# Lookups over 128 rows, a folded variance sum, and a later start of the next gathers in a conditioned MLP kernel

## The diff under test

The selection `rows` and the three tables get 128 rows in place of 96; the added quad is zero, set once at the start. The sum of squares is folded once: VectorE adds the upper 64 partitions to the lower 64; the high part of the folded sum goes to the lower half of one tile and the rest to its upper half, so that one matmul over 128 rows replaces two. GpSimd waits for the transposing transfer of the group's fourth h tile before it issues the next gathers, and takes the next reciprocal root (`rstd_x`) after three of them. The first three t lookups of the next group stand one unit of the second layer later, and some small operations change places on VectorE and ScalarE.

```diff
-        rows = sb("rows", [TROWS, GROUP], F32R)
-        tab = {n: sb(f"tab_{n}", [TROWS, D], F32R) for n in "tsb"}
+        rows = sb("rows", [P, GROUP], F32R)
+        tab = {n: sb(f"tab_{n}", [P, D], F32R) for n in "tsb"}
...
             nc.gpsimd.memset(half[:], -0.5).then_inc(half_set, 1)
             pool.wait_ge(half_set, 1)
+            nc.gpsimd.memset(tmp["b"][TROWS:P, 0:2, :], 0.0).then_inc(quad_zero, 1)
+            pool.wait_ge(quad_zero, 1)
...
                 gather_gc(f - 1)
                 rstd_a(f - 1)
                 if more:
-                    rstd_x(f)
+                    pool.wait_ge(halves_turned[TPG - 1], 16 * i)
                     gather_gb(f)
                     gather_gb(f + 1)
                     gather_gc(f)
+                    rstd_x(f)
                     gather_gb(f + 2)
...
             def split_sum(i):
-                act.wait_ge(sq_added, 3 * i + 3)
-                nc.scalar.activation(sum_r[:, 0, :], sq0[:], ACT.Copy).then_inc(sum_hi, 1)
+                act.wait_ge(sq_folded, i + 1)
+                nc.scalar.activation(sum_r[0:HALF, 0, :], sq0[0:HALF, :], ACT.Copy).then_inc(sum_hi, 1)
...
+            act.wait_ge(quad_zero, 1)
+            nc.scalar.activation(rows[TROWS:P, :], tab_raw["t"][TROWS:P, :], ACT.Copy).then_inc(quad_set, 1)
...
+            nc.scalar.activation(tab["b"][TROWS:P, :], tab_raw["s"][TROWS:P, :], ACT.Copy).then_inc(quad_set, 1)
...
                 u_out(i, 0)
                 if more:
-                    split_t(n, 0)
                     gate(n * TPG + 2)
                 u_out(i, 1)
                 if more:
+                    split_t(n, 0)
                     part_halves(n * TPG + 2)
+                u_out(i, 2)
+                if more:
                     split_t(n, 1)
-                u_out(i, 2)
...
+            def fold_sum(i):
+                dve.wait_ge(sq_added, 3 * i + 3)
+                nc.vector.tensor_tensor(sq0[0:HALF, :], sq0[0:HALF, :], sq0[HALF:P, :], ALU.add).then_inc(sq_folded, 1)
+                dve.wait_ge(sq_folded, i + 1)
+
             def low_sum(i):
                 dve.wait_ge(sum_hi, i + 1)
-                nc.vector.tensor_tensor(sum_r[:, 1, :], sq0[:], sum_r[:, 0, :].bitcast(F32), ALU.subtract).then_inc(sum_lo, 1)
...
+                nc.vector.tensor_tensor(sum_r[HALF:P, 0, :], sq0[0:HALF, :], sum_r[0:HALF, 0, :].bitcast(F32), ALU.subtract).then_inc(sum_lo, 1)
...
+            def find_root(i, between):
                 dve.wait_ge(var_read, i + 1)
-                inverse_root(sq[2], root[:], sq0[:], chain, root_ready)
+                begin_root(sq[2], root[:], sq0[:])
+                between()
+                end_root(sq[2], root[:], sq0[:]).then_inc(root_ready, 1)
...
                 low_t(i, 2)
                 add_square(i - 1, 3)
+                fold_sum(i - 1)
                 make_t(i, 3)
...
-                find_root(i - 1)
-                if i > 1:
-                    low_h(i, 3)
+                find_root(i - 1, lambda: low_h(i, 3))
...
                 low_hid(i, 2)
+                low_hid(i, 3)
                 if more:
                     pick_rows(n)
-                low_hid(i, 3)
-                if more:
                     low_rows(n)
...
-                pe.matmul(bank, vmat[:, 0:1].to_broadcast([P, P]), sum_r[:, 0, :], start=True, stop=False)
-                pe.matmul(bank, vmat[:, 0:1].to_broadcast([P, P]), sum_r[:, 1, :], start=False, stop=True).then_inc(turn_filled, 1)
+                pe.matmul(bank, vmat[:, 0:1].to_broadcast([P, P]), sum_r[:, 0, :], start=True, stop=True).then_inc(turn_filled, 1)
...
                 for o in range(C):
                     unit_u(i, o)
-                    if more and o < 3:
-                        gain("t", n, o)
+                    if more and o > 0:
+                        gain("t", n, o - 1)
```

More of the change, by code:

```diff
@@ L25 @@
 TROWS = 3 * QUAD
+HALF = P // 2
 EPS = 1e-5
@@ L118, in build @@
         b2_in, row_raw = ug[:, 2, :], ug[:, 3, 0:3 * C * QUAD]
-        tab_raw = {"t": tmp["b"][0:TROWS, 0, :], "s": tmp["b"][0:TROWS, 1, :]}
+        tab_raw = {"t": tmp["b"][:, 0, :], "s": tmp["b"][:, 1, :]}
         aff_raw, gc_stage = early_hi["l1"][:, 0:2, :], {1: early_hi["l1"][:, 2, :], 2: early_hi["l1"][:, 3, :]}
@@ L151, in build @@
         aw_max, aw_exp, aw_ready = sem("aw_max"), sem("aw_exp"), sem("aw_ready")
-        half_set, stat_set, vmat_set, vmat_ready = sem("half_set"), sem("stat_set"), sem("vmat_set"), sem("vmat_ready")
+        half_set, vmat_set, vmat_ready = sem("half_set"), sem("vmat_set"), sem("vmat_ready")
+        quad_zero, quad_set = sem("quad_zero"), sem("quad_set")
         tab_hi, tab_ready = {n: sem(f"tab_hi_{n}") for n in "ts"}, {n: sem(f"tab_ready_{n}") for n in "tsb"}
@@ L160, in build @@
             sem(n) for n in ("batch_copied", "bias_ready", "low_copied", "dsum_copied"))
-        style_ready, l1_sq, dco_in, dco_ready = (
-            sem(n) for n in ("style_ready", "l1_sq", "dco_in", "dco_ready"))
+        style_ready, l1_sq, dco_in = (sem(n) for n in ("style_ready", "l1_sq", "dco_in"))
         wr_scaled, wx_sum, w2_mean, b2_ready = (
@@ L176, in build @@
         v_done, rows_hi, rows_ready, b_used = sem("v_done"), sem("rows_hi"), sem("rows_ready"), sem("b_used")
-        sq_added, sum_hi, sum_lo, var_read, root_step, root_ready = (
-            sem(n) for n in ("sq_added", "sum_hi", "sum_lo", "var_read", "root_step", "root_ready"))
+        sq_added, sq_folded, sum_hi, sum_lo, var_read, root_ready = (
+            sem(n) for n in ("sq_added", "sq_folded", "sum_hi", "sum_lo", "var_read", "root_ready"))
         t_raw, t_hi, t_lo, t_used = sem("t_raw"), sem("t_hi"), sem("t_lo"), sem("t_used")
@@ L335, in _ @@
                 load_xT(0, c)
-            put("tab_s", tab_raw["s"], tab_src[1])
+            put("tab_s", tab_raw["s"][0:TROWS, :], tab_src[1])
             put_part("s", 5, 0)
@@ L555, in split_rows @@
                 after(act, b_used, i)
-                nc.scalar.activation(rows[:], sel_in[:].bitcast(F32), ACT.Copy).then_inc(rows_hi, 1)
+                nc.scalar.activation(rows[0:TROWS, :], sel_in[:].bitcast(F32), ACT.Copy).then_inc(rows_hi, 1)
             def hidden(i, o):
@@ L607, in _ @@
             put("aw", soft[:, 0, :], aw.rearrange("(a k) -> a k", a=1).to_broadcast([P, 6]))
-            put("tab_t", tab_raw["t"], tab_src[0])
+            put("tab_t", tab_raw["t"][0:TROWS, :], tab_src[0])
             act.dma_start(raw_w["t"][:, 0, :], int_w1[D:D + P, :]).then_inc(w_loaded["t"][0], 16)
@@ L895, in inverse_root @@
[L895 to L911, removed]
+                nc.vector.tensor_tensor(sum_r[HALF:P, 0, :], sq0[0:HALF, :], sum_r[0:HALF, 0, :].bitcast(F32), ALU.subtract).then_inc(sum_lo, 1)
+            def begin_root(v, y, h):
+                link(nc.vector.tensor_scalar(y.bitcast(I32), v.bitcast(I32), -0.5, MAGIC, ALU.mult, ALU.add))
+                link(nc.vector.tensor_tensor(h, y, y, ALU.mult))
+                link(nc.vector.tensor_tensor(h, v, h, ALU.mult))
+                link(nc.vector.scalar_tensor_tensor(out=h, in0=h, scalar=-10.0 / 3.0, in1=h, op0=ALU.add, op1=ALU.mult))
@@ new lines, in end_root @@
+            def end_root(v, y, h):
+                link(nc.vector.scalar_tensor_tensor(out=y, in0=h, scalar=5.0, in1=y, op0=ALU.add, op1=ALU.mult))
+                link(nc.vector.tensor_tensor(h, y, y, ALU.mult))
+                link(nc.vector.scalar_tensor_tensor(out=h, in0=h, scalar=-27.0 / 1024.0, in1=v, op0=ALU.mult, op1=ALU.mult))
+                return nc.vector.scalar_tensor_tensor(out=y, in0=h, scalar=9.0 / 16.0, in1=y, op0=ALU.add, op1=ALU.mult)
+            def find_root(i, between):
@@ L1128, in _ @@
                     dve.wait_ge(dco_in, 1)
-                    inverse_root(small[:, 1], dcoef[:], small[:, 0], link, dco_ready)
-                    dve.wait_ge(dco_ready, 1)
+                    begin_root(small[:, 1], dcoef[:], small[:, 0])
+                    link(end_root(small[:, 1], dcoef[:], small[:, 0]))
                     low_h(i, 2)
@@ L1133, in _ @@
                     x_moment(f)
-                if i == 1:
-                    low_h(i, 3)
-                find_root(i - 1)
-                if i > 1:
-                    low_h(i, 3)
+                find_root(i - 1, lambda: low_h(i, 3))
                 all_x1(i - 1)
@@ L1221, in gain @@
                     pe.wait_ge(tab_ready[which], 1)
+                    pe.wait_ge(quad_set, 1)
                 pe.matmul(bank, tab[which][:, c * P:(c + 1) * P], rows[:], start=True, stop=True).then_inc(turn_filled, 1)
@@ L1268, in first_offsets @@
                 pe.wait_ge(tab_ready["b"], 1)
+                pe.wait_ge(quad_set, 2)
                 for o in range(C):
```

## The program it belongs to

```python
def _ln(x, g, b):
    m = jnp.mean(x, axis=-1, keepdims=True)
    v = jnp.mean((x - m) ** 2, axis=-1, keepdims=True)
    return (x - m) * jax.lax.rsqrt(v + EPS) * g + b

def _mlp_ln(s, W1, b1, W2, b2, g, b):
    h = jax.nn.silu(s @ W1 + b1) @ W2 + b2
    return _ln(h, g, b)

# x: (8, 1024, 512); 8192 tokens of 512 features
h = _ln(x, pw_g[pathway_ids], pw_b[pathway_ids])          # 500 rows to choose from
h = _ln(h, cp_g[compartment_ids], cp_b[compartment_ids])  # 5 rows
t = _ln(x, tm_g[time_steps], tm_b[time_steps])            # 5 rows
m = x + _mlp_ln(memory_state, ...)[:, None, :]
n = x + _mlp_ln(noise_state, ...)[:, None, :]
r = x + _mlp_ln(resource_state, ...)[:, None, :]
s = _ln(x, ms_g[scale_type], ms_b[scale_type])            # 3 rows
w = jax.nn.softmax(aw)
cat = jnp.concatenate([w[0]*h, w[1]*t, w[2]*m, w[3]*n, w[4]*r, w[5]*s], axis=-1)
x = x + _mlp_ln(cat, int_W1, int_b1, int_W2, int_b2, int_g, int_be)
# then a modulated 512 x 512 layer with a residual
y = jnp.einsum('blc,oc->blo', x * styles[:, None, :], weight) * dcoefs[:, None, :]
out = x + jnp.clip(y + bias, -CLAMP, CLAMP)
```

## Where the time went without the edit

| | before |
|---|---|
| median time | 1160.05 us |
| profiled execution, its own time | 1159.39 us |
| span in the trace | 1157.6 us |
| TensorE busy | 1137.3 us (98%), 5036 matmuls |
| VectorE busy | 933.6 us (81%) |
| ScalarE busy | 676.0 us (58%) |
| GpSimd busy | 238.0 us (21%) |
| mean DMA rate | 117 GB/s |
| granted TensorE clock | 0.999 |

### Its profile

One profiled execution on the slowest core, in us unless ns is written; L12 is line 12 of the kernel. 1 busy time (PEld: TensorE's weight loads), 2 busy tenths in 40 slices (PEclk: granted clock), 3 DMA queues, 4 the chain that ended last, 5 costly groups with the idle time before them and its releaser, 6 DMA issues.

```text
span 1157.6 us, 14923 instructions
## 1 busy us (share of the span) xinstructions
PE 1137.3 (98%) x5036; PEld 925.2 (80%) x5036; DVE 933.6 (81%) x1752; ACT 676.0 (58%) x970; POOL 238.0 (21%) x268
## 2 busy tenths in 40 slices
PE   5999999999999999999999999999999999999998
PEld 4667888888888888888888888888888888888886
DVE  6898978879698787969879697896969879697836
ACT  3647475574746557375574746557375574747553
POOL 3441222213122211212212122220212212022000
PEclk9999999999999999999999999999999999999999
DMA  9953262333425233352423425333352424425001
GB/s 327 352 180 72 84 178 82 123 76 119 125 82 164 75 110 102 91 162 82 130 69 128 117 82 164 88 112 88 101 152 82 137 65 134 111 82 158 13 1 73
DMA packets 115372, 135.23 MB, mean 117 GB/s; under 512 B 69824, under 2 KB 70208, under 8 KB 115200
## 3 DMA queue, kind: packets, MB, share of 16 engines
q1 hardware_dynamic: 99872, 83.32, 25.6%
q0 software_dynamic: 14336, 50.34, 13.7%
q10 hardware_dynamic: 1088, 0.62, 0.2%
HBM read 101.74 MB, written 16.78 MB: 102 GB/s over the span
## 4 chain that ended last, share of the span: by engine, by line
PE 86%; DVE 9%; ACT 2%; issue 1%; DMA 1%; POOL 1%; SPq 0%; DVEq 0%; POOLq 0%; ACTq 0%
PE pre L1243 13%; PE pre L1247 13%; PE pre L1250 13%; PE uy L1301 5%; PE uy L1302 5%; PE uy L1304 5%; PE uy L1314 4%; PE uy L1317 4%; PE pre L1283 4%; PE uy L1315 4%; PE pre L1282 4%; PE pre L1281 4%; PE turn L1222 3%; PE pre L1264 1%; DMA ug<-x_in 1%
## 5 line engine op out<-in xcount | busy, mean ns | idle before, releaser
L435 POOL TENSOR_TENSOR ra<-vea,half 128x1 f32<-128x1 f32 x64 | 48.3, 754 | 374.9 <-DVE vea L825 374.9
L594 ACT ACTIVATE hi_a<-xT,style 128x512 fp32r<-128x512 f32 x60 | 43.5, 725 | 133.2 <-DVE xT L925 133.2
L1301 PE MATMUL uy<-hi_c,w_hi_w 128*128 128x512 f32 x256 | 101.4, 396 | 0.0
L602 ACT ACTIVATE ug<-uy,cols,dcoef 128x512 f32<-128x512 f32 x56 | 43.5, 776 | 98.5 <-PE uy L1317 98.5
L1304 PE MATMUL uy<-lo_c,w_hi_w 128*128 128x512 f32 x256 | 100.3, 392 | 0.3 <-DVE lo_c L880 0.2
L1281 PE MATMUL pre<-hi_b,w_hi_x 128*128 128x512 f32 x256 | 99.9, 390 | 0.6 <-DVE w_lo_x L1054 0.6
L1302 PE MATMUL uy<-hi_c,w_lo_w 128*128 128x512 f32 x256 | 100.0, 391 | 0.0
L1283 PE MATMUL pre<-lo_b,w_hi_x 128*128 128x512 f32 x256 | 99.7, 389 | 0.0
L1282 PE MATMUL pre<-hi_b,w_lo_x 128*128 128x512 f32 x256 | 99.6, 389 | 0.0
L857 DVE TENSOR_TENSOR lo_a<-tmp_a,hi_a 128x512 fp32r<-128x512 f32 x64 | 44.2, 690 | 66.3 <-ACT hi_a L521 66.2
L417 POOL DMA_INDIRECT gb<-pw_table,pw_ids x63 | 71.0, 1127 | 125.3 <-DMA whole_b<-gb 108.8
(11 more groups left out here) (241 smaller groups left out, 2934.1 us busy)
## 6 DMA issues: line engine op xcount, KB each, us to landing
xT<-x_turned SPq DMA_DIRECT2D x64, 256.0 KB, 2.8
out_turned<-xT SPq DMA_DIRECT2D x64, 256.0 KB, 2.0
xt<-x_in SPq DMA_DIRECT2D x62, 256.0 KB, 2.6
sel_in<-sel_ids SPq DMA_DIRECT2D x16, 192.0 KB, 2.8
raw_s<-int_w SPq DMA_DIRECT2D x2, 512.0 KB, 11.0
raw_h<-int_w SPq DMA_DIRECT2D x1, 1024.0 KB, 23.3
early_hi_w<-mlp_w SPq DMA_DIRECT2D x1, 1024.0 KB, 19.0
raw_w<-mlp_w SPq DMA_DIRECT2D x1, 1024.0 KB, 21.3
```

The source lines that it names most:

```text
L1301: pe.matmul(bank, w_hi["w2"][:, c, cut], hi["c"][:, c, :], start=c == 0, stop=False)
```

## On the chip

The edit saved 0.7% of the run time.

The kernel took 1152.18 us (median of 6 runs, 1152.02 to 1154.04) against 1159.94 us before on the same chips: 0.993 of the time, 95% interval 0.9915 to 0.9945, so 7.8 us less. The forecast was 1155 us with a range of 1152.2 to 1157.3; the time lies 0.02 us under the range and 2.8 us under the forecast.

The account below looks back on a forecast made before the run. The prediction took TensorE to bound the kernel: 1160.05 us less 3.5 us for the removed matmuls and 1.5 us for the padding gives 1155.05, rounded to 1155 us, range 1152.2 to 1157.3.

Parts of the forecast that it names:

- TensorE bounds it: In the steady state TensorE is busy for 69.00 of 69.00 us; only matmuls removed or made cheaper shorten a group.
- The matmul taken away: One of the variance pair's two matmuls goes in 15 groups, worth 0.235 us each, 3.5 us in all.
- The extra of the 96-row lookups: Eight shape changes a group cost some 0.03 us each; padding removes a third, 0.1 us a group, 1.5 us.
- the prediction's doubt: The variance pair, of 128 rows, shows part of the same extra, so 128 rows need not remove it.
- The order of the other engines counted as nothing: The fold, shifted lookups and order of GpSimd's work can only cost, if they make TensorE wait.
- The fold free: The fold adds at most 0.69 us of VectorE before the split sum, which has 3.0 us of room.
- The gathers cost nothing: The next group's third gather is issued without waiting for the fourth tile, so the earlier wait should cost little.

## Looking back

### Why the prediction was wrong

The prediction said that TensorE bounds the kernel, that one matmul less is worth 0.235 us in 15 groups (3.5 us), that padding the lookups to 128 rows takes away a third of a small extra (0.1 us a group, 1.5 us), and that all the rest (the fold on VectorE, the later lookups, the later gathers) costs nothing and gives nothing: 1155 us, with a range of 1152.2 to 1157.3. The kernel took 1152.18 us against 1159.94 us. That is only 0.02 us outside the range; what counts is that two of the terms were wrong, the padding by 1.0 us and the order of the other engines by 1.4 us.

- **TensorE bounds it: right.** In the steady state it is busy for 69.00 of 69.00 us before and after, and the time of a group fell from 69.215 to 68.72 us, with VectorE's busy time 12.6 us longer in all.
- **The matmul taken away: right.** With the folded variance alone, one matmul in place of two, a group took 68.972 us, 0.243 us less. What counts is the distance of two starts (0.227 us), not the 0.39 us that a matmul shows as its duration.
- **The extra of the 96-row lookups: seen, but mis-sized; this is the step that failed first.** The rows showed some 0.03 us at each of eight switches between a 128-row product and a 96-row lookup, 0.25 us a group. Because the variance pair of 128 rows showed some of it too, the prediction counted a third. With the padding alone and the same matmuls a group took 69.036 us, 0.18 us less and not 0.1 us: 2.5 us over the fourteen groups from the second on, not 1.5 us. With four of the 96-row lookups moved apart, and so three switches more, a group took 0.071 us more. So this part of the extra belongs to the switch between 96 and 128 rows. Around the variance pair some 0.04 us stayed with every matmul at 128 rows. There the prediction's doubt held; that part has another cause, which no run shows. The Trainium skill, in "TensorEngine Tiling (Array Packing)" under "Key Properties", says that changing the tiling mode drains TensorE; by that rule a 96-row lookup among 128-row products would pay at each change, if 96 rows count as another mode, which no run here shows. The trace agrees only in that each switch has a price, 0.024 us. It does not show TensorE emptied: the product behind a 96-row lookup starts 0.24 us after the lookup does, while the lookup is shown running for 0.40 us.
- **The order of the other engines counted as nothing: wrong, and the second step that failed.** The prediction asked only what the moves could cost. In the kernel before, the first lookup came just behind the selection that it reads: its weight load starts 0.12 us after the selection is ready, and shows 0.18 us of idle time ahead of it in every steady group. With the lookups and the selection put back to their early places in the whole change, a group took 0.05 us more (0.7 us over fourteen), and the stretch from the second group to the third 1.15 us more, with waits of 0.55 us (on a weight load) and 0.37 us on TensorE. The trace before has that last wait, 0.37 us, too, and a shorter one of 0.28 us on the weight load. There the stretch took 0.7 us more than a steady group, and in the changed kernel 0.0 us. So the later places gave 0.7 + 0.7 = 1.4 us where the prediction had nothing.
- **The fold free: right in the steady state, wrong once.** The prediction gave the split sum 3.0 us of room ahead of its matmul, and 2.3 us are left with the fold. From the first group to the second, where VectorE is behind, the addition made TensorE wait (0.21 and 0.34 us): this stretch took 47.02 us against 46.22 us, and 47.04 us with the fold alone.
- **The gathers cost nothing: right.** With the old order of the gathers in the whole change a group took 68.719 us, and the kernel 1153.09 us; the whole change took 1152.18 us and, run again later, 1153.33 us.

The main cause of the 7.8 us is thus TensorE's own work: 0.495 us less in every group of the steady state, 6.4 us of the 7.2 us of span over thirteen groups. It is made of the lost matmul and its surroundings (0.243 us with the fold alone), the lost switches (0.18 us with the padding alone) and the later lookups (0.05 us). The sum, 0.475 us, leaves 0.02 us. The traces have it at the first t lookup: up to the second one TensorE was slower than an even pace by 0.04 us before, 0.06 us with the padding alone, and 0.00 us with the whole change.

The prediction had 3.5 + 1.5 = 5.0 us. Measured by terms, the fourteen groups give 3.4 us for the matmul, 2.5 us for the padding, 0.7 us for the later places and 0.3 us of that remainder; the wait that is gone gives 0.7 us once, 0.8 us are given back, and 0.3 us lie at the start and the end. Within rounding that is the 7.2 us of span; the medians differ by 0.6 us more, which no single trace explains. What remains open is on which of the moves, the fourth rest of the hidden layer ahead of the selection or the later lookup, the one-time wait hangs most. The few tenths at the start differ from run to run.

### What to carry to other kernels

When one engine is busy all the time, its next gain is in what the trace shows between its instructions: compare the distance of starts at odd places with that in an even stretch, multiply by how often it returns, and test whether the extra goes with the shape. A contraction of 96 rows among products of 128 rows is worth padding with zeros, if the padding is set once: it cost nothing in the steady state here and gave 0.18 us in 69 us. And when work is moved to a later place, look for the wait it may end as well as for the one it may cause, above all in the first groups, where the other engines still catch up.

### What the runs showed of the hardware

- A matmul of 96 contraction rows and one of 128 keep TensorE for the same 0.23 us at 512 columns, though their shown durations differ a little (395 ns against 389 ns for the lookups). The Trainium skill says in "TensorE: Matmul & The Clock Gate", in the table under "Why this matters for your kernels", that a single matmul over 32 rows takes the same time as one over 128. No run here has a lookup over 32 rows; over 96 the trace shows the same.
- Not the 96-row matmul but the switch to it and back has a price among products of 128 rows: 0.024 us more a switch when lookups that stood in a row were moved apart, with no matmul added, and 0.18 us less over eight such places when the lookups were padded to 128 rows.
- Where a semaphore comes just before the matmul that waits for it, time was lost though the matmul's own row shows no wait. With the early lookups the products from the first lookup to the second took 0.05 us more than an even pace in the mean of the steady groups, with the late ones 0.00 us. The row that shows it is that of the weight load: with the selection ready at 647.85 it started at 647.97, after 0.18 us of idle time, and its matmul at 648.05; with the late lookups it had no idle time and stood 0.23 us ahead of its matmul. That the late semaphore is the reason is argued from these rows and not tested by itself.
